# VectorE instructions with at most one operand in SBUF, and a hidden layer that stays in PSUM

**Profiler page.** One profiled execution on the slowest core, in us unless ns is written; L12 is line 12 of the kernel. 1 busy time (PEld: TensorE's weight loads), 2 busy tenths in 40 slices (PEclk: granted clock), 3 DMA queues, 4 the chain that ended last, 5 costly groups with the idle time before them and its releaser, 6 DMA issues.

```text
span 9966.2 us, 185607 instructions
## 1 busy us (share of the span) xinstructions
PE 6448.1 (65%) x26240; PEld 5229.8 (52%) x26240; DVE 4333.9 (43%) x20554; ACT 4461.5 (45%) x12801; POOL 7476.7 (75%) x7889
## 2 busy tenths in 40 slices
PE   5666666666666666666666666666666666666666
PEld 4555555555555555555555555555555555555554
DVE  4534445344353443444534435344344453443533
ACT  3444444444444444444444444444444444444443
POOL 6777777777777777777777777777777777777776
PEclk7888878888888888888888887888888888888887
DMA  3444333333333333333333343333433333333333
GB/s 101 111 112 112 111 112 111 111 112 111 112 111 111 112 111 112 112 111 112 112 111 111 111 112 111 111 112 111 112 111 111 112 111 111 112 111 112 112 111 92
DMA packets 493197, 1101.82 MB, mean 111 GB/s; under 512 B 178944, under 2 KB 239488, under 8 KB 491776
## 3 DMA queue, kind: packets, MB, share of 16 engines
q0 software_dynamic: 377856, 1032.30, 36.6%
q1 hardware_dynamic: 79104, 37.66, 1.6%
q10 hardware_dynamic: 34816, 17.90, 0.8%
HBM read 1082.99 MB, written 4.19 MB: 109 GB/s over the span
## 4 chain that ended last, share of the span: by engine, by line
POOL 72%; issue 23%; PE 2%; DMA 2%; DVE 1%; POOLq 0%; ACT 0%; DVEq 0%; ACTq 0%
POOL rows L444 72%; PE ps_kv L985 2%; DMA rows<-in_table_dram,row_idx 2%; DVE hid_e L672 0%; PE ps_hid L985 0%; POOLq L440 0%; PE ps_c L985 0%; PE ps_sim L985 0%; POOLq L441 0%; DVE best_u L549 0%; DVE best_u L537 0%; PE ps_at L985 0%; DVE best L545 0%; DVE hid_g L673 0%; DVE pair_left L573 0%
## 5 line engine op out<-in xcount | busy, mean ns | idle before, releaser
L444 POOL DMA_INDIRECT rows<-in_table_dram,row_idx x7872 | 7472.8, 949 | 2445.4 <-issue 2429.2
L985 PE MATMUL ps_kv<-rows,diag 128*128 128x256 f32 x15744 | 4970.5, 478 | 2989.6 <-DMA rows<-in_table_dram,row_idx 2004.4
L985 PEld LDWEIGHTS ps_kv<-rows,diag 128*128 128x128 f32 x15744 | 3680.8, 242 | 3934.2 <-DMA rows<-in_table_dram,row_idx 1748.2
L802 ACT ACTIVATE diag<-ident,row_w 128x128 f32<-128x128 f32 x8192 | 3189.1, 401 | 2787.2 <-issue 2769.2
L467 DVE SCALAR_TENSOR_TENSOR ln_c<-ln_r,ln_ve 128x1 f32<-128x1 f32 x256 | 56.7, 221 | 1412.2 <-ACT ln_r L778 1412.2
L476 DVE TENSOR_TENSOR at_sm<-ps_at,causal 128x256 f32<-128x256 f32 x256 | 108.7, 425 | 1265.1 <-PE ps_at L985 1259.6
L823 ACT ACTIVATE at_p<-at_sm,at_negmax 128x128 f32<-128x128 f32 x512 | 201.2, 394 | 454.1 <-DVE at_negmax L478 362.2
L497 DVE SCALAR_TENSOR_TENSOR edge<-edge_raw 128x64 f32<-128x64 f32 x64 | 14.4, 226 | 816.5 <-ACT edge_raw L846 816.5
L594 DVE TENSOR_TENSOR apart<-ps_pair,top_place 128x640 f32<-128x640 f32 (+1 forms) x256 | 355.3, 1388 | 13.8
L597 DVE TENSOR_REDUCE row_f<-apart 128x32 f32<-128x640 f32 (+1 forms) x256 | 355.0, 1387 | 8.8
L528 DVE MAX8 best<-ps_sim 128x8 f32<-128x128 f32 x1024 | 229.9, 285 | 277.3 <-PE ps_sim L985 272.7
(11 more groups left out here) (152 smaller groups left out, 6777.1 us busy)
## 6 DMA issues: line engine op xcount, KB each, us to landing
side<-in_table_dram SPq DMA_DIRECT2D x23552, 1.0 KB
side<-in_table_dram ACTq DMA_DIRECT2D x17408, 1.0 KB
rows<-in_table_dram,row_idx POOLq DMA_INDIRECT x7872
x_in<-in_x_dram SPq DMA_DIRECT2D x64, 64.0 KB
out_dram<-out_sb SPq DMA_DIRECT2D x64, 64.0 KB
adj_in<-in_adj_dram SPq DMA_DIRECT2D x64, 32.0 KB
wq_pk_sb<-in_wq_pk_dram SPq DMA_DIRECT2D x1, 512.0 KB, 4.1
keys_sb<-in_keysT_dram SPq DMA_DIRECT2D x2, 256.0 KB, 5.3
```

Of the source, the lines that this page charges most:

```text
L444: pool.indirect_dma_start(out=rows[:, slot, j, :], out_offset=None, in_=table, in_offset=bass.IndirectOffsetOnAxis(ap=row_idx[:, t.p, h, j ...
L802: ins = A.activation(diag[:, h % 2, j, :], ident[:, :], ACT.Copy, scale=row_w[:, t.p, h, j:j + 1])
L985: return T.matmul(out, lhsT, rhs, start=start, stop=stop)
```

**Old kernel.**

- median of three runs: 9964.13 us (9963.6 to 9965.78)
- the profiled execution: 9967.97 us, span 9966.2 us
- busy: POOL (GpSimd): 7476.7 us (75%)
- busy: PE, TensorE matmul: 6448.1 us (65%)
- busy: ACT (ScalarE), DVE (VectorE): 4461.5 us (45%), 4333.9 us (43%)
- VectorE, nine candidate additions, L562 (five shapes together): 228 ns for the widest shape
- VectorE, `at_pn`, L483: 256 times, mean 428 ns
- VectorE, gelu products, L656 and L673: 128 times each, mean 411 and 425 ns

**Task.**

```python
def _pk(x, Wq_pk, pk_keys):                      # 8 heads, 2 x 128 keys, 16 best of each
    q = (x @ Wq_pk).reshape(b, n, 2, 8, 64).transpose(2, 0, 1, 3, 4)
    sim = jnp.einsum('pbnhd,pkhd->pbnhk', q, pk_keys)
    scores, idx = jax.lax.top_k(sim, 16)
    index = idx[0][..., :, None] + (idx[1] * 128)[..., None, :]
    score = scores[0][..., :, None] + scores[1][..., None, :]
    final_scores, pk_idx = jax.lax.top_k(score.reshape(b, n, 8, 256), 16)
    ...
k = jnp.einsum('bnhk,bnhkd->bnhd', kv_scores, keys_table[ind])     # 16 rows per node and head
v = jnp.einsum('bnhk,bnhkd->bnhd', kv_scores, values_table[ind])
attn = jax.nn.softmax(jnp.where(causal, einsum(q, k), neg), axis=-1)
...
h = jax.nn.gelu(sel @ w1 + b1)                   # 512 hidden features
y = h @ w2 + b2
```

**Modification.** The sums of VectorE get at most one SBUF tensor operand. In `pair_scores` the first eight keys of the second side are copied (scores) or written (row numbers) to eight free columns of `ps_pair`, and the candidate additions with `j0 < 8` read them from there; the block with `j0 = 8` still reads both operands from SBUF. `at_pn` is made by two `tensor_scalar` instructions, each with a per-partition scalar, in place of one product of two tensors. `hid` is no longer an SBUF tensor but the PSUM bank `ps_hid`, so the bias is added in place, and the two products of the gelu and ScalarE's square read it in PSUM; the square and the first product now wait for both halves.

```diff
--- before.py
+++ after.py
@@ -226,7 +226,6 @@
         rank_eq = sb("rank_eq", [P, 1])
         rank = sb("rank", [P, 1])
         scale_w = sb("scale_w", [P, 1])
-        hid = sb("hid", [P, HC, P])
         hid_q = sb("hid_q", [P, HC, P])
         hid_a = sb("hid_a", [P, HC, P])
         hid_e = sb("hid_e", [P, HC, P])
@@ -239,6 +238,7 @@
         ps_at = bank("ps_at")
         ps_c = bank("ps_c")
         ps_hid = bank("ps_hid")
+        hid = ps_hid
         ps_pair = ctx.enter_context(nc.psum_tensor("ps_pair", [P, 2 * QUAD, G], F32))
 
 
@@ -480,8 +480,9 @@
             def scores_norm(t, k):
                 dve.wait_ge(at_exp, t.n * 4 + k + 1)
                 then(V.reciprocal(at_rsum[:, :], at_sum[:, :]))
-                V.tensor_tensor(at_pn[:, :, :], at_p[:, :, :],
-                                at_rsum[:, :].unsqueeze(2).to_broadcast([P, 2, P]), ALU.mult).then_inc(at_norm, 1)
+                for b in range(2):
+                    ins = V.tensor_scalar(at_pn[:, b, :], at_p[:, b, :], at_rsum[:, b:b + 1], None, ALU.mult)
+                ins.then_inc(at_norm, 1)
 
 
 
@@ -553,11 +554,16 @@
 
                 dve.wait_ge(sim_used, t.n * 4 + 2 * d + 2)
                 mark(V.tensor_copy(best[:, QUAD:2 * QUAD, 0, :], best_u[:, :, 0, :]))
-                then(V.tensor_scalar(best[:, QUAD:2 * QUAD, 1, :], best_u[:, :, 1, :], float(NKEY), None, ALU.mult))
+
+                near = ps_pair[:, :, CAND:CAND + 8]
+                mark(V.tensor_copy(near[:, 0:QUAD, :], best[:, 0:QUAD, 1, 0:8]))
+                mark(V.tensor_scalar(near[:, QUAD:2 * QUAD, :], best_u[:, :, 1, 0:8], float(NKEY), None, ALU.mult))
+                then(V.tensor_scalar(best[:, QUAD:2 * QUAD, 1, 8:16], best_u[:, :, 1, 8:16], float(NKEY), None,
+                                     ALU.mult))
                 at = 0
                 for i0, ni, j0, nj in BLOCKS:
                     a = best[:, :, 0, i0:i0 + ni].unsqueeze(3).to_broadcast([P, 2 * QUAD, ni, nj])
-                    b = best[:, :, 1, j0:j0 + nj].unsqueeze(2).to_broadcast([P, 2 * QUAD, ni, nj])
+                    b = (near[:, :, j0:j0 + nj] if j0 < 8 else best[:, :, 1, j0:j0 + nj]).unsqueeze(2).to_broadcast([P, 2 * QUAD, ni, nj])
                     o = ps_pair[:, :, at:at + ni * nj].rearrange("p e (i j) -> p e i j", i=ni)
                     mark(V.tensor_tensor(o, a, b, ALU.add))
                     at += ni * nj
@@ -643,7 +649,8 @@
                 dve.wait_ge(ffn_in, t.n + 1)
                 for half in range(2):
                     cs = slice(half * HALF, (half + 1) * HALF)
-                    V.tensor_tensor(hid[:, cs, :], ps_hid[:, cs, :],
+
+                    V.tensor_tensor(hid[:, cs, :], hid[:, cs, :],
                                     b1_sb[:, cs].unsqueeze(2).to_broadcast([P, HALF, P]), ALU.add).then_inc(hid_ready, 1)
                 for g in range(2):
                     r = slice(g * G, (g + 1) * G)
@@ -652,7 +659,8 @@
             def t_gelu_arg(t):
                 for half in range(2):
                     cs = slice(half * HALF, (half + 1) * HALF)
-                    dve.wait_ge(hid_square, t.n * 2 + half + 1)
+
+                    dve.wait_ge(hid_square, t.n * 2 + 2)
                     then(V.tensor_tensor(hid_a[:, cs, :], hid_q[:, cs, :], hid[:, cs, :], ALU.mult))
                     V.tensor_scalar(hid_a[:, cs, :], hid_a[:, cs, :], -50.0, -GELU_C, ALU.max,
                                     ALU.mult).then_inc(gelu_arg, 1)
@@ -875,7 +883,8 @@
                 A.copy(mh_sb[:, 0:D], ps_c[:, 1, :]).then_inc(msg_h_sb, 1)
 
             def t_square(t, half):
-                act.wait_ge(hid_ready, t.n * 2 + half + 1)
+
+                act.wait_ge(hid_ready, t.n * 2 + 2)
                 cs = slice(half * HALF, (half + 1) * HALF)
                 own.then(A.activation(hid_q[:, cs, :], hid[:, cs, :], ACT.Square))
                 A.activation(hid_q[:, cs, :], hid_q[:, cs, :], ACT.Copy, bias=1.0, scale=GELU_A).then_inc(hid_square, 1)
```

**Estimate beforehand.** The prediction took GpSimd's row gathers to bound the kernel: 26 us of excess over the median, less about a sixth, gives some 22 us, with about 1 us of added cost; forecast 9943 us, range 9932 to 9960.

**After the run.** The edit hardly moved the run time (-0.2%).

The kernel takes 9943.49 us (median of 15 runs, 9942.83 to 9945.41) against 9963.95 us (median of 15 runs) before: a ratio of 0.998, with a 95% interval from 0.9972 to 0.9988. It is faster by 20.5 us, and by 22.5 us between the two profiled executions (span 9966.2 and 9943.7 us). The median gather took 946 ns in three of the traces of this case and 949 ns in the other four, which is 24 us over 7,872 gathers, so a time is set only against the kernel before in the same comparison, and traces with unlike medians by the growth of their stretched gathers.

The account below looks back on a forecast made before the run.

Parts of the forecast that it names:

- The gathers bound the kernel, the other engines follow.: GpSimd's row gathers and their issue gaps make 95% of the chain of waits; VectorE, ScalarE and TensorE follow their rhythm.
- An instruction with both operands in SBUF lengthens a gather.: At the candidate additions and at_pn, VectorE reading both operands from SBUF stretches gathers: 1.35 and 1.15 us, median 946 ns.
- What can be won is the excess of all gathers over the median, 26 us.: Over 7,872 gathers, busy 7472.8 us, only the time beyond 0.946 us each can be won: 26 us.
- About a sixth of it stays, at instructions left with two SBUF operands.: The second eight keys' candidate block and several short additions and products keep about a sixth, leaving a gain of some 22 us.
- The added instructions cost about 1 us at the start and the end.: Extra VectorE instructions in pair scores and at_pn, and the gelu's square waiting for both halves, cost about 1 us, an estimate.
- The strongest way to the other side: the two scalings that replace at_pn's product hold gathers more often than it did, and undo the gain.: at_pn's two SBUF-to-SBUF scalings cost 26 us through held gathers, time ending near 9969 us; slower was given 0.08.

**Why the prediction was right.**

The main cause of the outcome: GpSimd's gathers set the end, and the rewritten VectorE instructions no longer hold them up. Gathers that took over 955 ns had grown by 30.3 us in sum before and by 6.5 us after; the four rewritten groups held 27.1 us before and 0.9 us after (0.8 at at_pn's scalings, 0.1 at the scaling of the candidates' last eight row numbers). The sum of all gathers fell from 7472.8 to 7448.7 us, the span from 9966.2 to 9943.7.

- *The gathers bound the kernel, the other engines follow.* Right. Gathers and their issue gaps are 92% of the chain of waits after the change. VectorE's busy time rose by 38.1 us while the kernel got 20.5 us faster, and with 641 us more of VectorE products with one operand in PSUM it was still 17.0 us faster than the kernel before (9966.31 against 9983.27 us in the same comparison).
- *An instruction with both operands in SBUF lengthens a gather.* Right, and shown by a pair of kernels that differ in nothing but the memory of two scale columns of 1,536 added products: 10006.89 us with them in SBUF, 9966.31 in PSUM. 302 of the 473 gathers that met such a product grew in the one, 3 of 482 in the other.
- *What can be won is the excess of all gathers over the median, 26 us.* Slightly low: counted gather by gather the stretched ones had grown by 30.3 us. The others lie a little below the median, 4.5 us in sum, and hide that much.
- *About a sixth of it stays, at instructions left with two SBUF operands.* Low: 6.5 of 30.3 us stayed, about a fifth, and not all of it where it was expected. The candidate block that still reads both operands from SBUF was in progress 125 ns into a single gather in its 128 executions, and that gather took 951 ns; what stayed sits mostly at top_d, an untouched difference of two SBUF tensors (1.9 us; none before, when no gather met it at that moment), the scaling of hid_a (1.6 us), at_pn's scalings (0.8 us) and the normalization's (0.7 us). Of these only top_d has two SBUF operands: the other three are scalings of one tensor from SBUF to SBUF. The two errors were opposite, and 22 us forecast stands beside 24.1 measured on the gathers. So the mechanism was right, but that 9943.49 us came out within 0.5 us of the 9943 forecast is luck.
- *The added instructions cost about 1 us at the start and the end.* The trace after is 1.5 us longer up to its first gather, and 0.3 us longer behind the start of its last.
- *The strongest way to the other side: the two scalings that replace at_pn's product hold gathers more often than it did, and undo the gain.* It did not come. With that part of the change alone the kernel took 9980.71 us against 9987.97 for the kernel before, within its interval but not slower. In the traces before and after the whole change, the gathers decide it. The scalings were in progress at 99 gathers and stretched 21, by 76 ns at most, 0.8 us in sum; the product stretched 46 of 85, by up to 251 ns. What a gather loses ends with the instruction that holds it, and a scaling of 128x128 has a median of 286 ns where the product of 128x256 had 425.

The Trainium skill, "SBUF — State Buffer", section "SBUF: two separate sides", says that VectorE and GpSimd share one pair of SBUF ports as an exclusive lock, and that an instruction with two SBUF inputs takes part in it only against a GpSimd operation that reads SBUF. The gather reads its row numbers from the SBUF tensor row_idx, and the pair of kernels agrees: 40.6 us between a product with two SBUF operands and the same product with one. The ports themselves no trace shows.

**What to carry to other kernels.**

Where GpSimd's gathers are the chain that ends last, look at their maximum beside their median, and at what VectorE was doing when the long ones began: VectorE, 43% busy and off the path, still lengthened it by some 30 us here. Put the second operand of the sums and products that run beside gathers in PSUM, even if it is only a broadcast column: an instruction took no longer with it there (227 against 228 ns, 407 against 411), and the 38.1 us of VectorE time that the change adds, copies into PSUM among it, lie beside the gathers. A scaling from SBUF to SBUF is no sure way out, for it can still hold a gather (0.8 us at at_pn's, 1.6 us at hid_a's). Price such a change by the summed growth of the stretched gathers, and expect small instructions nobody touched to take up a little of it, since each edit shifts them against the gathers.

**What the runs showed of the hardware that was not expected.**

**The moment that counts is short.** Before the change, these are products at_pn near a gather's start, out of the trace; the first two columns count from that start, all in ns:

| product began | product ended | gather grew by |
|---|---|---|
| -308 | 118 | 3 |
| -278 | 146 | 19 |
| -158 | 267 | 141 |
| -47 | 378 | 251 |
| -42 | 456 | 0 |
| 20 | 456 | 0 |
| 107 | 533 | 0 |

A product that began earlier than about 45 ns before the gather, and was still running about 127 ns after its start, kept the gather until it ended. One that began between 42 ns before and about 30 ns after was itself kept: it ended at 456 ns wherever it began. One that began later hurt neither, though the gather had most of its 946 ns to go. The Trainium skill, "SBUF — State Buffer", section "SBUF: two separate sides", says that whichever of the two starts first has the ports "for the whole instruction". For the product this trace agrees (the gather waited to its end); for the gather it does not: past its first stretch, products ran their usual 425 ns beside it.

**One operand in SBUF is not always enough.** The scaling of hid_a reads one tensor and writes to SBUF, and after the change it stretched 23 of the 34 gathers that it met, by up to 106 ns. Scalings from SBUF to SBUF also wait for the gather. at_pn's instruction before, then after (duration ns min/median/max):

```profile
L483 DVE TENSOR_TENSOR at_pn<-at_p,at_rsum x256: 424/425/499, 121.6 to 9933.5; 128x256 f32<-128x256 f32 x128
```

```profile
L484 DVE TENSOR_SCALAR at_pn<-at_p,at_rsum x512: 272/286/530, 123.4 to 9910.5; 128x128 f32<-128x128 f32 x171
```

The longest product lost 74 ns; the longest scaling lost 244. In the trace the scalings that began between 465 and 660 ns after a gather's start nearly all ended at 993 to 997 ns, wherever they began. That wait is VectorE's and cost no time here. The reciprocal of the gelu, 1746 ns from SBUF to SBUF, was in progress at 178 gathers before the change and stretched none; products and sums with an operand in PSUM, the wide reductions and the searches for maxima stretched next to none (after the change the candidate additions none of 119, before it the reductions of 1,728 columns 2 of 199, by 11 ns, and the first search for maxima none of 139).
